# Decoder layer on 8 cores: the tail computes the second norm's consumers from the first norm's rows and the memory shares

### What does this kernel compute?

```python
x = x + _L0_attn_ref(_layernorm(x), w_qkv, w_o)                 # 16 heads of 128
x = x + _L0_xattn_ref(_layernorm(x), ctx_2048, mask_BxS2_bk0)   # 64 memory rows
x = x + _L0_ffn_ref(_layernorm(x), W, bias, rw1, rb1, rw2, rb2, A, B, gates)

# _L0_xattn_ref
scores = einsum('bsd,bmd->bsm', hidden_states, memory_tokens) / sqrt(512)
attn = softmax(where(mask, scores, -1e30))
out = einsum('bsm,bmd->bsd', attn, memory_tokens)               # 0 if no row is valid

# _L0_ffn_ref: 16 experts, rank 16, two chosen
h = silu(x @ rw1.T + rb1)                                       # 64 wide
logits = (h @ rw2.T + rb2)[:, :16] + gates
topv, topi = top_k(logits, 2); coeff = scatter(softmax(topv), topi)
xa = einsum('ni,eri->ner', x, A)                                # 256 wide
out = x @ W.T + bias + einsum('ner,eor->no', xa * coeff[:, :, None], B)
```

### Which lines change?

The memory rows are centred in the heads, turned, split and put as 64 further columns beside the factor and router columns (xaw_sp, 320 columns, becomes 384 wide). In the tail the centred x1 is turned and split, and one chain of matmuls per tile gives factor sums, router rows and memory scores. The shares are normalised before they are turned; what the memory read adds to each sum comes from the shares times mx, the product of the memory rows with the same 384 columns. The second variance comes from dot products of shares with scores and with the share sums, and the second centred tile is the first one plus the read. Router and weights are worked out with tokens on partitions, the weighted factors are turned instead of the coefficients, and parts of the base product change places. Matmuls of ones stand at other waits.

```diff
-        x1T = E[:, (LAST - 1) % 2, 0:NK, 0:OWN]
+        c1T = xT[:, :, :, OWN:SQ]
...
+            def turn_memory():
+                pe.wait_ge(mem_centred, 1)
+                for k in range(NK):
+                    mm = nc.tensor.transpose(k_ps[:, k * M:(k + 1) * M], mem[:, k * P:(k + 1) * P], ident[0:M, 0:M])
+                mm.then_inc(memT_done, 1)
...
+                if h == MEM_HEAD:
+                    turn_memory()
...
+                if h == MEM_HEAD:
+                    pe.wait_ge(memT_split, 1)
...
+            def memory_factors(of):
+                for k in of:
+                    for i, (fm, fx) in enumerate(((HI, HI), (HI, LO), (LO, HI))):
+                        mm = nc.tensor.matmul(mx_ps[0:M, 0:XM], xaw_sp[:, fm, k, XW:XM], xaw_sp[:, fx, k],
+                                              start=(k == 0 and i == 0), stop=(k == NK - 1 and i == 2))
+                return mm
...
+            def rows(t):
+                def part(k, fc, fx, start, stop):
+                    return nc.tensor.matmul(row_ps[t][:, 0:XM], c1T[:, fc, k, t * P:(t + 1) * P], xaw_sp[:, fx, k],
+                                            start=start, stop=stop)
+                pe.wait_ge(c1_hi, t + 1)
                 for k in range(NK):
-                    mm = nc.tensor.matmul(ms_ps[t][:, 0:M], x1T[:, k, t * P:(t + 1) * P], memT[:, k],
-                                          start=False, stop=(k == NK - 1))
+                    part(k, HI, HI, k == 0, False)
+                    part(k, HI, LO, False, False)
+                nc.tensor.matmul(row_ps[t][:, XW:XM], ones[0:1, :], pen_r[0:1, :], start=False, stop=False)
+                pe.wait_ge(c1_split, t + 1)
+                for k in range(NK):
+                    mm = part(k, LO, HI, False, k == NK - 1)
                 mm.then_inc(ms_done, 1)
...
+            def share_products(out_ap, t, rhs, start):
+                at = slice(t * P, (t + 1) * P)
+                nc.tensor.matmul(out_ap, eT_sp[:, HI, at], rhs(HI), start=start, stop=False)
+                nc.tensor.matmul(out_ap, eT_sp[:, HI, at], rhs(LO), start=False, stop=False)
+                pe.wait_ge(eT_split, t + 1)
+                return nc.tensor.matmul(out_ap, eT_sp[:, LO, at], rhs(HI), start=False, stop=True)
...
+            memory_factors(range(NK - 1))
+            first_centred_turn(0)
+            memory_factors(range(NK - 1, NK)).then_inc(mx_done, 1)
+            first_centred_turn(1)
+            keep_warm(out_ps[1], 1)
+            rows(0)
+            rows(1)
+            turn_shares(0)
+            keep_warm(out_ps[1], 2)
+            share_rows(0)
+            keep_warm(out_ps[1], 1)
+            turn_shares(1)
+            share_reads(0)
+            keep_warm(out_ps[1], 1)
+            share_rows(1)
+            share_reads(1)
+            keep_warm(score_ps[2], 2)
+            second_turn(0)
+            keep_warm(score_ps[2], 2)
...
             pe.wait_ge(x2_hi, 1)
             base_high(0, range(NK // 2))
-            for k in range(NK):
-                factor(hidden_ps, hidden, k, HI, HI, k == 0, False)
-                factor(hidden_ps, hidden, k, LO, HI, False, False)
...
-            first_factors(0, range(NK))
-            first_factors(1, range(NK // 2))
+            second_turn(1)
+            pe.wait_ge(h_ready, 1)
+            for t in range(NTO):
+                mm = nc.tensor.transpose(hT_ps[:, t * P:(t + 1) * P], h_rows[:, t], ident[:, :])
+            mm.then_inc(hT_done, 1)
+            base_high(0, range(NK // 2, NK))
             pe.wait_ge(hT_ready, 1)
             for t in range(NTO):
                 mm = nc.tensor.matmul(lg_ps[:, t * NE:(t + 1) * NE], hT[:, t * P:(t + 1) * P], rw2T[:, :],
                                       start=True, stop=True)
             mm.then_inc(lg_done, 1)
-            first_factors(1, range(NK // 2, NK)).then_inc(xa_done, 1)
-            base_high(0, range(NK // 2, NK))
+            pe.wait_ge(x2_split, 1)
             base_low(0)
+            pe.wait_ge(sums_ready, NTO)
+            base_high(1, range(NK))
+            pe.wait_ge(x2_split, NTO)
+            base_low(1)
+            base_high(2, range(NK // 2))
             for t in range(NTO):
-                pe.wait_ge(coeff_ready, t + 1)
+                pe.wait_ge(wx_ready, t + 1)
                 for a in range(NA):
-                    mm = nc.tensor.transpose(out_ps[t][:, a * P:(a + 1) * P], coeff[:, t, a * P:(a + 1) * P],
-                                             ident[:, :])
-                mm.then_inc(coeffT_done, 1)
-            for piece in range(1, len(Y_PIECES)):
-                base_high(piece, range(NK))
-                base_low(piece)
+                    mm = nc.tensor.transpose(out_ps[t][:, a * P:(a + 1) * P], wx[:, t, a * P:(a + 1) * P], ident[:, :])
+                mm.then_inc(wxT_done, 1)
+            base_high(2, range(NK // 2, NK))
+            base_low(2)
...
+            def memory_probabilities(t):
+                dve.wait_ge(mem_e_ready, t + 1)
+                link(nc.vector.reciprocal(mem_rz[:, t:t + 1], mem_z[:, t:t + 1]))
+                nc.vector.tensor_scalar(mem_e[:, t], mem_e[:, t], mem_rz[:, t:t + 1], valid[:, :], ALU.mult, ALU.mult)\
+                    .then_inc(p_ready, 1)
...
+            def second_variance(t):
+                dve.wait_ge(with_memory, t + 1)
+                link(nc.vector.scalar_tensor_tensor(p_sums[:, t], share_ps[t][:, XW:XM], 1.0, mem_e[:, t], ALU.mult,
+                                                    ALU.mult, accum_out=square2[:, t:t + 1]))
+                link(nc.vector.scalar_tensor_tensor(square2[:, t:t + 1], cross[:, t:t + 1], var_eps[:, t:t + 1],
+                                                    square2[:, t:t + 1], ALU.add, ALU.add))
+                ins = nc.vector.tensor_scalar(var2_eps[:, t:t + 1], square2[:, t:t + 1], 1.0 / D, None, ALU.mult)
+                ins.then_inc(var_ready, 1)
+            def second_centre(t):
+                dve.wait_ge(read_done, t + 1)
+                nc.vector.tensor_tensor(centred[:, t], read_ps[t][:, :], centred[:, t], ALU.add).then_inc(c2_ready, 1)
...
+            memory_maximum(0)
+            memory_probabilities(0)
+            score_sum(0)
+            memory_maximum(1)
+            shares_low(0)
+            memory_probabilities(1)
+            score_sum(1)
+            shares_low(1)
+            second_variance(0)
+            second_variance(1)
+            second_centre(0)
+            summed = [mark(row_sums(t, slice(ER, XW))) for t in range(NTO)]
+            for t in range(NTO):
+                join(summed[t])
+                dve.wait_ge(rstd_ready, NTO + 3 + t)
+                nc.vector.scalar_tensor_tensor(z[:, t], sums[:, t, ER:XW], rstd[:, t:t + 1], rb1_b[:, :], ALU.mult,
+                                               ALU.add).then_inc(z_ready, 1)
+            second_centre(1)
+            dve.wait_ge(z_ready, NTO)
+            dve.wait_ge(tanh_ready, 1)
+            nc.vector.scalar_tensor_tensor(h_rows[:, :, :], tanh_z[:, :, :], 1.0, z[:, :, :], ALU.add, ALU.mult)\
+                .then_inc(h_ready, 1)
+            second_mean(0)
+            second_mean(1)
+            dve.wait_ge(x2_hi, 1)
+            turned_low(x2T, out_ps[0], 0, x2_split)
+            dve.wait_ge(hT_done, 1)
+            nc.vector.tensor_copy(hT[0:RH, :], hT_ps).then_inc(hT_ready, 1)
+            for t in range(NTO):
+                row_sums(t, slice(0, ER)).then_inc(sums_ready, 1)
+            dve.wait_ge(x2_hi, NTO)
+            turned_low(x2T, out_ps[1], 1, x2_split)
```

More of the change, by code:

```diff
@@ L89, in decoder_half @@
         W_sp = sb("W_sp", [P, 2, NK, D], f32r)
-        xaw_sp = sb("xaw_sp", [P, 2, NK, XW], f32r)
+        xaw_sp = sb("xaw_sp", [P, 2, NK, XM], f32r)
         BT_sp = sb("BT_sp", [P, 2, NA, D], f32r)
         bias_b = sb("bias_b", [P, D])
[L93 to L96, removed]
+        mx_sp = sb("mx_sp", [M, 2, XM + M], f32r)
+        z = sb("z", [P, NTO, RH])
+        tanh_z = sb("tanh_z", [P, NTO, RH])
+        h_rows = sb("h_rows", [P, NTO, RH])
         hT = sb("hT", [RH + 1, OWN])
[L98 to L101, removed]
+        wx = sb("wx", [P, NTO, ER])
+        wxT_sp = sb("wxT_sp", [P, 2, NTO, ER], f32r)
+        sums = sb("sums", [P, NTO, XW])
+        p_sums = sb("p_sums", [P, NTO, M])
+        rb1_b = sb("rb1_b", [P, RH])
         warm = sb("warm", [P, 1])
@@ L212, in decoder_half @@
         tail_turned = sem("tail_turned")
-        x1_copied = [sem(f"x1_copied{t}") for t in range(NTO)]
+        mem_centred = sem("mem_centred")
+        memT_done = sem("memT_done")
+        memT_hi = sem("memT_hi")
+        memT_split = sem("memT_split")
+        mx_done = sem("mx_done")
+        mx_hi = sem("mx_hi")
+        mx_split = sem("mx_split")
+        c1_hi = sem("c1_hi")
+        c1_split = sem("c1_split")
         mem_hi = sem("mem_hi")
@@ L223, in decoder_half @@
         x2_split = sem("x2_split")
-        rrow_done = sem("rrow_done")
```

(121 more changed lines are left out.)

218 lines of the change are left out of this document (90 added, 128 removed).

### What did one profiled run look like?

How to read it: one execution, slowest core, us unless ns; L and a number is a source line. 1 busy time by engine, 2 the same in 40 slices (tenths; PEclk the granted TensorE clock), 3 DMA queues, 4 the chain that set the end, 5 groups by cost and what they waited for, 6 DMA issues and landing times.

```text
span 223.9 us, 4345 instructions; the slowest of 8 cores (222.5 to 223.9 us)
## 1 busy us (share of the span) xinstructions
PE 215.5 (96%) x1114; PEld 181.2 (81%) x1114; DVE 142.9 (64%) x324; ACT 121.6 (54%) x275; POOL 137.7 (61%) x146
## 2 busy tenths in 40 slices
PE   7599999999999999999999999999999999998995
PEld 6389888888888888888888888888888888676884
DVE  2475776575757665757884747474747477468473
ACT  2345776464646565656475656575656555155110
POOL 2426576767686979696978686868697924010500
PEclk9999999999999999999999999999999999999999
DMA  5944405784918060605050506050501010000002
GB/s 130 285 147 142 143 1 97 206 202 165 258 46 247 36 190 0 187 0 192 1 189 3 188 1 188 1 192 1 187 13 37 1 49 0 0 0 3 1 4 94
DMA packets 7609, 21.42 MB, mean 96 GB/s; under 512 B 1632, under 2 KB 2016, under 8 KB 7456
## 3 DMA queue, kind: packets, MB, share of 16 engines
q1 hardware_dynamic: 7296, 21.13, 31.6%
q10 hardware_dynamic: 288, 0.00, 0.1%
HBM read 20.61 MB, written 0.52 MB: 94 GB/s over the span
## 4 chain that ended last, share of the span: by engine, by line
PE 89%; DMA 3%; DVE 2%; ACT 2%; issue 1%; SPq 0%; POOL 0%; DVEq 0%; ACTq 0%; POOLq 0%
PE score_ps L458 19%; PE q_ps L429 6%; PE q_ps L430 6%; PE k_ps L430 6%; PE k_ps L429 6%; PE q_ps L431 6%; PE k_ps L431 6%; PE out_ps L429 3%; PE out_ps L430 3%; PE out_ps L431 3%; PE vc_ps L431 3%; PE vc_ps L430 3%; PE vc_ps L429 3%; DMA w_raw<-in_w_first 3%; PE k_ps L452 1%
## 5 line engine op out<-in xcount | busy, mean ns | idle before, releaser
L353 POOL TENSOR_TENSOR w_sp<-w_raw,w_sp 128x512 fp32r<-128x512 f32 x47 | 62.9, 1342 | 9.3 <-ACT w_sp L709 6.1
L886 DVE TENSOR_REDUCE negm<-score_ps 128x1 f32<-128x512 f32 x63 | 43.1, 690 | 33.8 <-PE score_ps L458 33.7
L743 ACT ACTIVATE E<-score_ps,negm 128x512 f32<-128x512 f32 x63 | 43.3, 691 | 25.6 <-DVE negm L886 25.4
L458 PE MATMUL score_ps<-qk 128*128 128x512 f32 x189 | 48.4, 391 | 0.0
L458 PEld LDWEIGHTS score_ps<-qk 128*128 128x128 f32 x189 | 34.4, 188 | 6.7 <-issue 0.2
L709 ACT ACTIVATE w_sp<-w_raw 128x512 fp32r<-128x512 f32 x48 | 30.0, 625 | 5.9 <-DMA w_raw<-in_w_first 5.9
L905 DVE SCALAR_TENSOR_TENSOR acc<-E,rz,acc 128x256 f32<-128x256 f32 x45 | 26.2, 582 | 8.2 <-DVE rz L893 8.2
L350 POOL TENSOR_TENSOR acc_sp<-acc,ones 128x256 fp32r<-128x256 f32 x15 | 9.2, 614 | 28.4 <-DVE acc L905 28.4
L429 PE MATMUL q_ps<-xT,w_sp 128*128 128x512 f32 x60 | 23.5, 392 | 0.0
L430 PE MATMUL q_ps<-xT,w_sp 128*128 128x512 f32 x60 | 23.5, 392 | 0.0
L431 PE MATMUL q_ps<-xT,w_sp 128*128 128x512 f32 x60 | 23.3, 389 | 0.0
(11 more groups left out here) (212 smaller groups left out, 422.4 us busy)
## 6 DMA issues: line engine op xcount, KB each, us to landing
w_raw<-in_wqkv SPq DMA_DIRECT2D x15, 768.0 KB, 5.8
wo_raw<-in_wo SPq DMA_DIRECT2D x16, 256.0 KB, 3.5
x_rows<-in_x SPq DMA_DIRECT2D x4, 256.0 KB, 5.1
W_raw<-in_WT SPq DMA_DIRECT2D x1, 1024.0 KB, 8.1
w_raw<-in_w_first SPq DMA_DIRECT2D x3, 256.0 KB, 7.6
xaw_raw<-in_xaw SPq DMA_DIRECT2D x1, 640.0 KB, 6.6
BT_raw<-in_BT SPq DMA_DIRECT2D x1, 512.0 KB, 5.8
bias_b<-in_bias SPq DMA_DIRECT2D x1, 256.0 KB, 4.7
```

Of the source, the lines that this page charges most:

```text
L353: return nc.gpsimd.tensor_tensor(dst, src, hi.bitcast(fp32), ALU.subtract)
L458: return nc.tensor.matmul(score_bank(h, t)[:, :], qk[:, h % 2, 0, fq, t * P:(t + 1) * P], qk[:, h % 2, 1, fk, :], start=start, stop=stop)
L743: nc.scalar.activation(E[:, h % 2, t], score_bank(h, t)[:, :], ACT.Exp, bias=negm[:, h % 2, t:t + 1], accum_out=zsum[:, h % 2, t:t + 1])\
L886: nc.vector.tensor_reduce(negm[:, h % 2, t:t + 1], score_bank(h, t)[:, :], AX.X, ALU.max, negate=True).then_inc(max_ready, 1)
```

### What were the times without the change?

| what | value |
|---|---|
| median of three runs | 226.01 us (225.29 to 227.67) |
| the profiled execution | 225.54 us, span of its slowest core 223.9 us |
| busy share: PE, PEld | 96%, 81% |
| busy share: DVE, ACT, POOL | 64%, 54%, 61% |
| share of the chain that ended last: PE | 89% |
| granted TensorE clock, all cores | 0.999 to 1.0 |
| first residual of the tail | 194.65 us after the span's start |

### What did the forecast say?

It took the tail to be bound by small-tile handoffs between VectorE, ScalarE and TensorE, not TensorE's work. Late router +1.2, later wx +0.4, moved base work -1.9 gave -0.3 us; forecast 225.7 us, range 223.9 to 227.3.

### What happened to the run time?

The edit cost 1.4% of the run time.

The changed kernel takes 228.79 us (median of four runs, 228.58 to 229.33), the kernel before on the same chip 225.65 us (median of four, three of which are those of the first section): a ratio of 1.0138, 95% interval 1.0091 to 1.0184. It is slower by 3.1 us; forecast was 0.3 us faster, in a range up to 227.3 us. Executions in which a die as a whole was slower at a lower clock are left out of all ratios.

The account below looks back on a forecast made before the run.

Parts of the forecast that it names:

- MAX8 to the weighted factors: In the tail's router: from the first MAX8 to the weighted factors remain 1.9 us.
- The first MAX8: Start of the router's MAX8 in the tail: placed near 213.6 us, before at 212.35, so 1.2 us later.
- The first tile of x2: Second centring in the tail: x2 about 3 us later, but hidden rows and factors no longer wait for it.
- The base products moved: Second tile's base product runs while TensorE waits for the router: -1.9 us, against +0.4 us for later wx.
- The way to slower: VectorE's order mid-tail: variances, centrings and sums queue 2 us longer than counted, router starts that much later, 228.0 us.
- Slower by over 1%: Whole kernel: outcome more than 1% slower than before, given chance 0.10.

### Why was the prediction wrong?

**The main cause.** The kernel became 3.1 us slower (228.79 against 225.65 us), and about 2.2 us of that are two side effects which the prediction did not have: TensorE lost its clock on one or two of the eight cores, and GpSimd's bias additions held up VectorE on the chain. With seven more matmuls of ones and the additions moved behind the weighted factors, and nothing else changed, the kernel took 226.00 us against 225.10 us of the kernel before, so that 0.39% of the 1.38% was left. Nearly all of that rest is the tail, 27.44 us long instead of 26.64 us: the router is later than the moved base products can pay back.

**The clock: no term for it.** I summed the durations at 2.4 GHz, as every row of the tail of before had them. In the changed kernel the granted clock of the slowest core was 0.50 for 6.7 us, and its tail took 30.49 us against 28.37 us at full clock. Ahead of the fall, TensorE had done 3.8 matmuls per us between short waits for shares of 64 columns, where it had done 6.0. This is caused by too little work and not by too much: with seven more matmuls of ones none of the eight traced tails lost its clock, and no core of nine executions had the mean of 0.985 that such a fall gives (227.82 us, ratio 1.0105); with all nine matmuls of ones taken out all eight cores lost it (229.38 us, ratio 1.0154). The Trainium skill, "TensorE: Matmul & The Clock Gate", Part 1, says that the chip sets this clock by how busy TensorE has been; these runs agree in that added matmuls of ones kept 2.4 GHz and left-out ones brought 1.2 GHz on every core. The busy time of the profile does not tell the two apart, though: the stretch ahead of the fall was busy for 3.44 of 3.70 us, and one of the kernel before, busy for 3.13 of 3.70 us, kept 2.4 GHz. Which measure of work decides stays open. I had read the idle time of TensorE in the tail as free. The fall cost 2.1 us on each core it hit, and the metric is the slowest of eight.

**MAX8 to the weighted factors: taken as 1.9 us, measured 2.87 us.** I carried the step over from before, with the same small VectorE instructions. But in the changed kernel the second mean and ScalarE's new copy come first, so GpSimd's two additions of the bias run at 213.75 to 216.30 us instead of under the hidden rows. The first instruction on `second`, 16 elements per partition, took 1368 ns instead of 234 ns: it began at 214.96 us, 0.05 us ahead of GpSimd's second addition and with the first one still running, and ended 0.03 us behind the second. With the additions behind the weighted factors both took 234 ns, and the tail fell from 28.37 to 27.29 us. In the kernel without any matmuls of ones, where `second` came later, it took less the less was left of the addition (331 to 1169 ns on the eight cores). The kernel before shows what looks like the same collision elsewhere, though no run moved it: its `half_z` took 957 ns and ended 0.15 us after GpSimd. The Trainium skill, "SBUF — State Buffer", section "SBUF: two separate sides", says that VectorE and GpSimd share one pair of ports under an exclusive lock, and that VectorE instructions with two SBUF inputs need it against a GpSimd instruction that reads SBUF. `second` reads `iota` and `e_gap` from SBUF, and its 1368 ns agree with waiting for the whole of the other instruction, which took 1293 ns. The rows of the kernel before:

```profile
208.24 2.53 POOL L423 TENSOR_TENSOR x_rows<-x_rows,bias_b 128x512 f32<-128x512 f32 x2
...
209.96 0.96 DVE L1090 TENSOR_SCALAR half_z<-z,half_rb 64x256 f32<-64x256 f32 x1
```

**The first MAX8: forecast 1.2 us later, measured 2.42 us later.** The mechanism was right (a chain of 384 columns in front of the scores), the size was not. I priced a tile at 12 matmuls of 0.18 us, 2.1 us. The pace was right (eight in 1.57 us with a last one of 0.34 us make 0.176 us each; length divided by count would count that last one in full and give 0.20). But the chain does not run through at that pace: the row of the mask stands inside it, 1.50 us after the first matmul of a tile, the next matmul comes 0.23 us later, and the next tile 0.80 us after that, 2.53 us a tile. The wait for the low halves inside the chain cost nothing, as VectorE had written them by 198.33 us, 1.3 us before they were needed. The chain also began 0.28 us later, behind the last memory factors, the second tile's turn and a matmul of ones. The scores came 1.90 and 3.42 us later instead of 1.1 and 2.1. With 11 of the 12 sum matmuls left out and the scores first, MAX8 came 0.98 us earlier at full clock than in the kernel with the matmuls of ones and the later additions; putting the scores first alone, with all sums kept, made it 0.8 us later, since TensorE's queue is in order and the sums then stood ahead of the shares. So about 1 us of the 2.4 us is the work of the sum chains. The other 1.4 us lie in what remains of the chain, with its normalising, variances and sums on VectorE; no run divided them further. The timeline at full clock shows where a part may lie: the hidden rows were ready at 211.15 us but turned only at 212.14, with four matmuls of the base product and the turn of the second tile of x2 between, and the logits, done at 213.80 us, were read at 214.22, behind VectorE's low half of x2.

**The first tile of x2: forecast about 3 us later, measured 4.83 us later** (turned at 15.86 instead of 11.03 us after the first residual). The direction was right and the size was not. As forecast, the router no longer waits for it.

**The base products moved: forecast 1.9 us back less 0.4 us, measured 1.65 us back.** From the coefficients to the factor product it took 3.87 us, and from the weighted factors 2.22 us. This step held; it was too small to pay for the 2.42 + 0.95 us ahead of it.

**The way to slower** that I named was a router 2 us later than counted through VectorE's queue, with 228.0 us. The weighted factors did come 2.2 us later than counted, but 0.95 us of that was GpSimd's hold on VectorE, which I had not named, the mask and the late start made the scores up to 1.3 us later, and how much VectorE's queue added is not shown. Slower by over 1% got a tenth of the chances.

### What carries over to other kernels?

Where a change makes a stretch wait more or issue thinner matmuls, ask what the clock will be there on every core, and look at mean and minimum clock of all cores, as one of eight that drops sets the time. Mark each GpSimd instruction on the timeline and ask which VectorE instructions it will lie beside after the change: an addition off the path costs nothing until a VectorE instruction on the path lies beside it. When two results share one matmul chain to save instructions, the one with the longer chain of small steps behind it pays for the width of both; and moving it ahead helps only if the rest is not then put in front of its followers in an in-order queue.

### What did the runs show of the hardware that was not expected?

The clock fell although the profile counts TensorE as busy all the time. With most of the sums left out, core 2 was busy 2.00 of 2.00 us in each window from 194 to 206 us, and its clock was at 0.55 in the window from 200 us, by when 20 of 24 matmuls of 64 columns had run. The Trainium skill, "Trainium Kernel Development and Optimization", section "Performance Expectations", warns that matmul busy time is a bad metric for how close a kernel is to its roofline; in these rows it does not tell the clock either. On which core it fell changed from execution to execution of one program (cores 0 and 5, then 6, then 0, then 0 and 3), though in the traced execution their instructions stood at equal distances until then. Each core may or may not lose it in such a stretch, and among eight at least one did each time.

An instruction of 16 elements per partition can take 1.37 us, six times its own length, beside an instruction of another engine; its group in the trace shows it only in the spread between shortest and longest (223 and 1368 ns).
